# The output stage of a fused block: its last batch in one block of four tiles, or in two of two

**Trace summary.** One profiled execution on the slowest core, in us unless ns is written; L12 is line 12 of the kernel. 1 busy time (PEld: TensorE's weight loads), 2 busy tenths in 40 slices (PEclk: granted clock), 3 DMA queues, 4 the chain that ended last, 5 costly groups with the idle time before them and its releaser, 6 DMA issues. The chain is left out here.

```text
span 1606.7 us, 26822 instructions
## 1 busy us (share of the span) xinstructions
PE 1412.6 (88%) x9991; PEld 848.3 (53%) x9991; DVE 1124.1 (70%) x1457; ACT 948.2 (59%) x1440; POOL 519.7 (32%) x411
## 2 busy tenths in 40 slices
PE   6999996999963975879999999999785999999996
PEld 4455543555441542416676767774232666666663
DVE  6888856577864977577788888875676866556551
ACT  7787833345451864507777777777433866665550
POOL 0122200000031216128999999997410000000000
PEclk9999998999975986969999999999896999999998
DMA  7888760000047339401443535352462966666540
GB/s 231 281 294 287 247 213 33 1 1 1 1 153 287 112 102 229 127 20 38 86 98 75 107 64 107 67 169 56 148 210 99 331 196 233 236 206 205 208 146 25
DMA packets 161651, 230.18 MB, mean 143 GB/s; under 512 B 46172, under 2 KB 79071, under 8 KB 160520
## 3 DMA queue, kind: packets, MB, share of 16 engines
q1 hardware_dynamic: 155704, 202.61, 41.9%
q0 software_dynamic: 5840, 26.14, 4.8%
HBM read 169.62 MB, written 52.59 MB: 138 GB/s over the span
## 5 line engine op out<-in xcount | busy, mean ns | idle before, releaser
L1793 POOL TENSOR_TENSOR t_low<-t_e 128x1024 bf16<-128x1024 f32 x185 | 365.0, 2001 | 50.0 <-ACT t_e L1840 50.0
L1878 DVE TENSOR_REDUCE t_nmax<-t_psM 128x1 f32<-128x1024 f32 x256 | 309.7, 1222 | 75.5 <-PE t_psM L1961 73.6
L1840 ACT ACTIVATE t_e<-t_psE 128x512 f32<-128x512 f32 x512 | 277.9, 595 | 106.2 <-PE t_psE L1983 98.9
L1961 PE MATMUL t_psM<-kst,qst 96*64 96x512 bf16 x1024 | 189.7, 408 | 13.2 <-DVE t_nmax L1878 7.0
L2478 PE MATMUL e_psG<-late_flat,e_w1p 128*128 (+1 forms) x1536 | 171.1, 274 | 15.8 <-DVE e_hT L2422 11.2
L1983 PE MATMUL t_psE<-qst,kst 99*64 99x512 bf16 x1024 | 182.5, 388 | 1.2
L2478 PEld LDWEIGHTS e_psG<-late_flat,e_w1p 128*128 128x128 bf16 x1536 | 150.5, 98 | 36.7 <-DVE e_hT L2422 9.1
L1997 PE MATMUL t_psO<-t_e,vst 128*33 128x512 bf16 x768 | 163.9, 391 | 3.7 <-POOL t_low L1793 3.7
L2493 PE MATMUL e_psO<-e_w2p,e_hT 128*128 128x512 bf16 x768 | 167.1, 379 | 0.0
L1961 PEld LDWEIGHTS t_psM<-kst,qst 96*64 96x64 bf16 x1024 | 88.7, 113 | 77.5 <-DVE t_nmax L1878 34.9
L2493 PEld LDWEIGHTS e_psO<-e_w2p,e_hT 128*128 128x128 bf16 x768 | 75.2, 98 | 88.9
(11 more groups left out here) (281 smaller groups left out, 2371.1 us busy)
## 6 DMA issues: line engine op xcount, KB each, us to landing
piece<-in_L_ffn_w SPq DMA_DIRECT2D x32, 1024.0 KB, 14.0
xres<-in_L_ffn_w SPq DMA_DIRECT2D x32, 1024.0 KB, 14.8
wT<-ternary POOLq DMA_DIRECT2D x8, 1536.0 KB, 24.0
kst<-keys SPq DMA_DIRECT2D x96, 128.0 KB, 3.6
c_rows<-in_ctx SPq DMA_DIRECT2D x8, 1024.0 KB, 8.6
xres<-in_L_ffn_wg SPq DMA_DIRECT2D x8, 1024.0 KB, 5.9
xres<-in_L_ffn_wu SPq DMA_DIRECT2D x8, 1024.0 KB, 6.7
xres<-in_L_ffn_wd SPq DMA_DIRECT2D x8, 1024.0 KB, 6.1
```

The lines of the kernel that those rows point to most:

```text
L1793: nc.gpsimd.tensor_tensor(low[:, low_slot(h, u), :, :], e32[:, slot(h, u), :, :], upper(h, u), ALU.subtract).then_inc(lo_pool, 1)
L1840: nc.scalar.activation(e32[:, slot(h, u), i, :], psE[:, i, :], ACT.Exp, scale=SC).then_inc(expd, 1)
L1878: nc.vector.tensor_reduce(nmax[:, h // G % 2, h % G, u:u + 1], banks_of(place_of_max(b, m)).rearrange("p a t -> p (a t)"), AX_X, ALU.max, ...
L1961: last = nc.tensor.matmul(banks_of(place_of_max(b, m))[side * SIDE:(side + 1) * SIDE, i, :], qst[0:KR, g, h % G, s0:s0 + SIDE], kst[0:KR, ...
```

**Timings so far.**

| what | before |
| --- | --- |
| time, median of 3 runs | 1611.4 us (1607.4 to 1612.32) |
| the profiled execution's own time, span | 1608.41 us, 1606.7 us |
| TensorE (PE) busy over the span | 1412.6 us, 88% |
| VectorE (DVE), ScalarE (ACT) busy | 1124.1 us, 948.2 us |
| output stage, first and last projection start (psG) | 1153.5 us, 1219.0 us |
| first matmul of the expert stage | 1244.81 us |

**Computes.**

```python
ctx = jnp.einsum('bhst,bhtd->bhsd', attn, V)
ctx = ctx.transpose(0, 2, 1, 3).reshape(B, S, D_MODEL)
return ctx @ Wo.T + bo
...
x = x + jnp.tanh(g_xattn[1]) * _L1_xattn_ref(_layernorm(x, axis=-1), ctx_2048, ...)
x = x + jnp.tanh(g_ffn[1]) * _L1_ffn_ref(_layernorm(x, axis=-1), ...)
```

**Change tried.** The tiles come in units: one for each of the first three batches, and two units of two tiles for the last. GpSimd's power, VectorE's update, normalising and low part go by units. TensorE projects tiles 12 and 13, transposes 8 and 9, projects 14 and 15, transposes 10 and 11, and then 12 to 15. VectorE updates 12 and 13 before it copies tile 9; ScalarE copies tile 8, casts 12 and 13, copies 10, casts 14 and 15, and then copies 12 and 14. Helpers that took a batch take a tile.

```diff
+    units = [range(b * QD, (b + 1) * QD) for b in range(LAST)] + [range(LAST * QD, LAST * QD + 2), range(LAST * QD + 2, B * QD)]
...
-                for b in range(B):
-                    q = slice(b * QD, (b + 1) * QD)
-                    pool.wait_ge(veps_ready, b + 1)
+                for i, unit in enumerate(units):
+                    q = slice(unit.start, unit.stop)
+                    pool.wait_ge(veps_ready, i + 1)
                     nc.gpsimd.tensor_tensor(rstd[:, q], veps[:, q], half[:, q], ALU.pow).then_inc(rstd_ready, 1)
...
-                for b in range(B):
-                    x_high(b)
+                for b in range(LAST):
+                    for t in units[b]:
+                        x_high(t)
                     if b + 2 < B:
                         high(b + 2)
-                    x_copy(b)
+                        for t in units[b][::2]:
+                            x_copy(t)
+                for k in range(2):
+                    x_copy(units[LAST - 1][2 * k])
+                    for t in units[LAST + k]:
+                        x_high(t)
+                for k in range(2):
+                    x_copy(units[LAST + k][0])
...
-                for b in range(B):
+                for b in range(LAST):
                     update(b)
                     normalise(b)
                     x_low(b)
                     if b + 2 < B:
                         divide(b + 2)
                         low(b + 2)
-                    x_copy(b)
+                        for t in units[b][1::2]:
+                            x_copy(t)
+                for k in range(2):
+                    update(LAST + k)
+                    x_copy(units[LAST - 1][2 * k + 1])
+                    normalise(LAST + k)
+                    x_low(LAST + k)
+                for k in range(2):
+                    x_copy(units[LAST + k][1])
...
-                project(0)
-                for b in range(B):
-                    if b + 1 < B:
-                        project(b + 1)
-                    transposes(b)
+                for t in units[0]:
+                    project(t)
+                for b in range(LAST - 1):
+                    for t in units[b + 1]:
+                        project(t)
+                    for t in units[b]:
+                        transposes(t)
+                for k in range(2):
+                    for t in units[LAST + k]:
+                        project(t)
+                    for t in units[LAST - 1][2 * k:2 * k + 2]:
+                        transposes(t)
+                for k in range(2):
+                    for t in units[LAST + k]:
+                        transposes(t)
```

More of the change, by code:

```diff
@@ L2130, in high, with x_high, x_copy @@
                                              bias=bias[:, k:k + 1]).then_inc(c_hi, 1)
[L2132 to L2143, removed]
+                def x_high(t):
+                    act.wait_ge(normed, t + 1)
+                    if t >= 4:
+                        act.wait_ge(xposed, t - 3)
+                    nc.scalar.copy(xpair[:, t % 4, 0, :], xn[:, t % 4, :]).then_inc(hi_done, 1)
+                def x_copy(t):
+                    act.wait_ge(xposed, t + 1)
+                    nc.scalar.copy(xe_v[:, t % QD, t // QD, :, :, :],
+                                   psX[:, 0, :, :].rearrange("p r (e s) -> p r e s", s=PER)).then_inc(even_copied, 1)
                 act.wait_ge(o.consts_loaded, 32)
@@ L2167, in low, with update @@
                                                        cpair[:, b % 2, 0, k, :], ALU.add, ALU.subtract).then_inc(c_lo, 1)
-                def update(b):
-                    for t in range(b * QD, (b + 1) * QD):
+                def update(i):
+                    for t in units[i]:
                         dve.wait_ge(projected, t + 1)
@@ L2175, in update, with normalise @@
                         nc.vector.bn_stats(stats[:, t, :], xres[:, t, :]).then_inc(stats_ready, 1)
-                    for t in range(b * QD, (b + 1) * QD):
+                    for t in units[i]:
                         dve.wait_ge(stats_ready, t + 1)
                         nc.vector.bn_aggr(mom[:, t, :], stats[:, t, :]).then_inc(mom_ready, 1)
-                    dve.wait_ge(mom_ready, (b + 1) * QD)
-                    q = slice(b * QD, (b + 1) * QD)
+                    dve.wait_ge(mom_ready, units[i].stop)
+                    q = slice(units[i].start, units[i].stop)
                     nc.vector.tensor_scalar(veps[:, q], mom[:, q, 1], EPS, None, ALU.add).then_inc(veps_ready, 1)
-                def normalise(b):
-                    dve.wait_ge(rstd_ready, b + 1)
-                    for t in range(b * QD, (b + 1) * QD):
+                def normalise(i):
+                    dve.wait_ge(rstd_ready, i + 1)
+                    for t in units[i]:
                         if t >= 4:
@@ L2189, in normalise, with x_low @@
                                                 ALU.subtract, ALU.mult).then_inc(normed, 1)
-                def x_low(b):
-                    for t in range(b * QD, (b + 1) * QD):
+                def x_low(i):
+                    for t in units[i]:
                         dve.wait_ge(hi_done, t + 1)
@@ L2195, in x_low, with x_copy @@
                                                 ALU.subtract).then_inc(lo_done, 1)
[L2197 to L2201, removed]
+                def x_copy(t):
+                    dve.wait_ge(xposed, t + 1)
+                    nc.vector.tensor_copy(xe_v[:, t % QD, t // QD, :, :, :],
+                                          psX[:, 1, :, :].rearrange("p r (e s) -> p r e s", s=PER)).then_inc(odd_copied, 1)
                 low(0)
@@ L2215, in _ @@
                         low(b + 2)
-                    x_copy(b)
+                        for t in units[b][1::2]:
[7 more added lines that the diff above has]
+                    x_copy(units[LAST + k][1])
             @block.tensor
             def _(pe):
[L2220 to L2243, removed]
+                def project(t):
+                    b = t // QD
+                    if t % QD == 0:
+                        pe.wait_ge(c_lo, (b + 1) * KC)
+                    if t >= 4:
+                        pe.wait_ge(updated, t - 3)
+                    n = 0
+                    for ra, rb in ((0, 0), (0, 1), (1, 0)):
+                        for k in range(KC):
+                            nc.tensor.matmul(psG[:, t % 4, :], cpair[:, b % 2, ra, k, t % QD * P:(t % QD + 1) * P],
+                                             woT[:, rb * KC + k, :], start=(n == 0), stop=False)
+                            n += 1
+                    nc.tensor.matmul(psG[:, t % 4, :], o.bones[:, :], o.brows[:, :], start=False,
+                                     stop=True).then_inc(projected, 1)
@@ new lines, in transposes @@
+                def transposes(t):
+                    pe.wait_ge(lo_done, t + 1)
+                    if t >= 2:
+                        pe.wait_ge((even_copied, odd_copied)[t % 2], t // 2)
+                    for r in range(2):
+                        for k in range(KC):
+                            last = nc.tensor.transpose(psX[:, t % 2, r * KC + k, :], xpair[:, t % 4, r, k * P:(k + 1) * P],
+                                                       ident[:, :])
+                    last.then_inc(xposed, 1)
```

**Outcome.** New time over old: 0.9965, so close to no change.

The changed kernel takes 1603.91 us (median of 16 runs, 1598.62 to 1612.17) against 1609.93 us (median of 16, 1606.71 to 1612.32). The ratio is 0.9965 with a 95% interval of 0.9951 to 0.9978, so 5.6 us of 1609.93 (3.5 to 7.9). The fall is 0.35%, and its interval (0.22 to 0.49%) reaches under 0.3%. The forecast was 1605.5 us, within 1600.5 to 1609.5.

The account below looks back on a forecast made before the run. The prediction took a chain through VectorE, handling the last batch as four tiles, to bound the kernel; two pairs and a tail end the stage 5.9 us earlier, so 1611.4 - 5.9 = 1605.5 us, range 1600.5 to 1609.5.

Parts of the forecast that it names:

- VectorE's wait behind the transposes: Last batch: projections complete at 1213.25 us, VectorE free from 1215.15 us, update only at 1222.79 us, after copying the third batch's transposes.
- tail of copies and transposes: After 1228.4 us: ScalarE's copy of tile 12 behind casts, 1.0 us; transposes of 14 and 15, 1.9 us; VectorE's last copy, 0.7 us.
- the first pair's low parts: VectorE, tiles 12 and 13: update, statistics, moments, epsilon, GpSimd wait, normalising and low part end near 1221.8 us.
- the last projection: TensorE: two transposes (1.1 us) and two projections of 3.0 us each, done near 1220.6 us, so the second pair need not wait.
- the second pair's low parts: VectorE, tiles 14 and 15: finds its projections ready and ends its low parts near 1228.4 us.
- the last copy: VectorE's end of the stage: near 1231.5 us where it was 1237.4 us, 5.9 us less.
- moments and epsilon: VectorE, within each pair of the last batch: claimed to take 0.3 us.
- the wait for GpSimd: VectorE, within each pair: 1.12 us, with the 0.69 us copy fitting inside.
- take the first pair at once: VectorE, last batch: the change lets it start the first pair at once instead of copying the third batch's transposes first.
- the lead carries through because TensorE is never idle: Expert stage: TensorE busy 40.67 us of 40.2 us from its first matmul, so the 5.9 us earlier start reaches the end.
- The rival: Finer engine turns and a clock falling in TensorE's shorter bursts delay the second pair, giving 1614 us; slower by over 0.3%: 0.03.

**Why the prediction was right, and what it laid the gain to.**

All distances are from the anchor, VectorE's first update of the third batch, in one trace of each kernel; "stage" is from there to VectorE's last copy. In the kernels of the last three rows one part of the change stands alone or is put back.

| kernel | stage, us | first expert matmul, us | ratio to before (95%) |
| --- | --- | --- | --- |
| before | 33.77 | 41.19 | 1 |
| whole change | 27.43 | 34.82 | 0.9965 (0.9951 to 0.9978) |
| VectorE's order alone | 27.12 | 34.62 | 0.9961 (0.9948 to 0.9975) |
| TensorE's order alone | 33.18 | 40.60 | 0.9998 (0.9984 to 1.0012) |
| whole change, TensorE's order put back | 29.21 | 36.67 | 0.9977 (0.9962 to 0.9993) |

**The main cause.** Before, VectorE's copies of tiles 9 and 11 stood ahead of its update of the last batch, and their transposes stood on TensorE behind all four projections. VectorE was idle for 5.22 us and 1.11 us before these copies, 6.33 us together, while projections it could have used were complete. With the update ahead of the copies, and nothing else changed, the stage was 6.65 us shorter and the kernel took 1602.42 us against 1607.89 us (ratio 0.9961). The whole change shortened the stage by 6.34 us. The Trainium skill (PSUM — Partial Sum Buffer, section "Engine vs sequencer instructions") states that the queues of ScalarE, VectorE and GpSimd are strict first in, first out; the traces agree, as VectorE sat 5.22 us before a copy with its next work ready behind it.

**The path through the stage was named rightly.** The prediction said that VectorE's wait behind the transposes bounds this stretch, and that VectorE takes the update at once when the order allows it. With the change the update of the last batch began 11.46 us after the anchor where it had begun 19.17 us after it.

**The steps of the sum.** The prediction followed VectorE through two pairs of tiles and a tail of copies and transposes. With the 1.21 us taken off by which this execution ran later, the first pair's low parts ended at 1221.7 us (forecast 1221.8), the last projection at 1220.6 us (forecast 1220.6), the second pair's low parts at 1228.2 us (forecast 1228.4) and the last copy at 1231.1 us (forecast near 1231.5). Within a pair two terms missed against each other: moments and epsilon took 0.50 us (forecast 0.3) and the wait for GpSimd 0.81 us with the copy in it (forecast 1.12), so a pair took 6.60 us (forecast 6.7). The power itself took 0.70 us for two tiles where it took 1.01 us for four. The tail was oversized, and its sum is not consistent: its terms, 1.0, 1.9 and 0.7 us, are 3.6 us one after the other, which from 1228.4 us gives 1232.0 us and a gain of 5.4 us, not the 1231.5 and 5.9 that stand in the forecast. Measured, 2.84 us passed between the last low part and the end, because ScalarE's copy of tile 12 started at 1228.52 us, 0.9 us before VectorE's low parts ended at 1229.42 us. So the stage gained 6.34 us, 0.4 us more than the 5.9 us of the forecast.

**What failed: the credit given to the pairs.** The prediction let VectorE "take the first pair at once" and built its sum pair by pair, as if the block had to be split for it. The split is not needed. VectorE's order alone gave a stage of 27.12 us, and its time cannot be told from that of the whole change. In both, VectorE has hardly a wait between the third batch's low parts and its copy of tile 13 (0.90 us idle with the whole change, 0.79 and 0.18 us with VectorE's order alone), so what is left there is its own work, which the halves do not shorten. With the pairs a copy runs inside each wait for GpSimd's power, and 0.22 us of the former 1.12 us stay idle. In the one block with VectorE's order alone, the copies of tiles 9 and 11 and a wait of 0.79 us between them fill 1.99 us from the end of the epsilon to normalising, against 0.81 us in each of the two pairs and a wait of 0.23 us in each for ScalarE. TensorE's new order gains next to nothing by itself (a stage of 33.18 us, with a 5.83 us wait before the copy of tile 11 in place of the two), and with the halves it is worth 1.8 us of stage, since a copy of tile 9 then stands between the pairs and waited 1.99 us without it.

**What failed: that the lead carries through because TensorE is never idle.** The prediction took TensorE's lack of idle time in the first 40 us of the expert stage for the rest, and did not ask at which clock TensorE would run. The lead reached the expert stage whole (6.37 us at the first matmul). Then the first 192 projections took longer in the changed kernel, at a mean granted clock of 0.88 where it was 0.94 before (the first line is of the kernel before), and the lead was 4.96 us when the second expert's projections began:

```profile
1244.81 22.53 PE L2478 MATMUL e_psG<-late_flat,e_w1p 128*128 x192 [4.67 <-DVE e_w1p L2414]
1239.65 23.94 PE L2502 MATMUL e_psG<-late_flat,e_w1p 128*128 x192 [4.67 <-DVE e_w1p L2438]
```

From the fifth expert on TensorE does wait, once in each of the last four experts (2.39, 2.89, 3.01 and 2.86 us before; 1.51, 2.85, 1.19 and 2.79 us with the change), for a VectorE that has waited for a store of the output. Both lines are of the kernel before:

```profile
1421.70 1.41 DVE L2437 SCALAR_TENSOR_TENSOR e_outs<-e_psO,gates,e_base 128x512 f32<-128x512 f32 x2 [8.31 <-DMA out<-e_outs]
1425.97 10.65 PE L2478 MATMUL e_psG<-late_flat,e_w1p 128*128 x96 [2.39 <-DVE e_hT L2422]
```

The chain that ended last runs there through SyncE's DMA issues and a store of 18.88 us, and these too came earlier by about 6 us (the store started at 1536.84 us before and at 1531.96 us after, which is 6.09 us by distance from the anchor). So TensorE's shorter waits took back most of what the clock had cost, and the lead was 6.11 us when the last expert's second half of projections began. By this chain it was the transfers that carried the lead there, and not a TensorE that is never idle. At the end of the span the lead was 4.51 us (403.08 us from the anchor before, 398.57 us after). The chain of what ended last, of the kernel before and of the changed one:

```profile
1560.29 10.64 PE e_psG L2478 x96
```

```profile
1555.39 12.31 PE e_psG L2502 x96
```

The same 96 matmuls took 1.67 us longer in the changed kernel, and no wait followed that could take it back. The windows of 25 us about them show the granted clock, the third number from the end, at 1.00 before and 0.93 after:

```profile
1548.62:1573.62 25.00, 22.14 (x191) 18.39 (x190) 9.41 (x12) 11.81 (x25) 0.00 (x0) 1.00 0.16 61
```

```profile
1549.83:1574.83 25.00, 22.16 (x155) 15.78 (x154) 10.29 (x13) 8.65 (x18) 0.00 (x0) 0.93 0.14 53
```

This loss is read from single profiled executions. The timed gain of 5.6 us (3.5 to 7.9) holds both 6.3 us and 4.5 us, so its size in a typical run stays open. That the forecast of 5.9 us lies so near to 5.6 us is in part luck: the stage gained more than forecast, and the expert stage carried less of it to the end.

**The rival.** The way to a slower kernel, finer turns and a clock that falls in short bursts of TensorE, did not come about in the stage: with the pairs, the projections between 1214.62 and 1221.76 us ran as fast as before (2.76 us for 12 matmuls). A lower clock did cost 1.4 us in the first expert's projections, far less than the 8.5 us that it would have taken to reach 1614 us.

**What to carry to other kernels.**

In a kernel like this one, before splitting a block into finer units, look at the idle time ahead of each instruction of an in-order engine and at what stood ready behind it: moving one instruction group over another gave here all that three edits together gave. Work whose input stands late in another engine's queue (copies of transposes behind projections) belongs behind work whose input is ready, best into a wait that is there anyway, as the copy of tile 9 went under the power on GpSimd. A split brings its own order needs with it: the halves without the matching order on TensorE gave back 1.8 us of stage. And an engine that is never idle in the first part of the next stage does not show that it bounds the rest: look at the later experts too.

**What the runs showed of the hardware that was not expected.**

The last expert's second half of projections, 96 matmuls behind a wait of 2.7 to 2.9 us, took 12.31 us in the profiles of the three kernels whose stage is shorter by over 4 us (the whole change, VectorE's order alone, and the change with TensorE's order put back), and 10.64 us in the profiles of the other two (the kernel before, and TensorE's order alone). With VectorE's order alone the granted clock of the 25 us about it was 0.93 as well, and with TensorE's order alone 1.00:

```profile
1548.44:1573.44 25.00, 22.24 (x155) 15.67 (x154) 10.30 (x13) 8.64 (x18) 0.00 (x0) 0.93 0.14 52
```

```profile
1549.88:1574.88 25.00, 22.23 (x191) 18.37 (x190) 9.59 (x13) 11.73 (x25) 0.00 (x0) 1.00 0.16 61
```

The wait ahead of them was alike in both groups (2.86 us before, 2.79 us with the whole change). Elsewhere in the expert stage 96 such matmuls took 10.65 us behind a wait of 3.05 us (VectorE's order alone, fifth expert) and 12.32 us behind one of 2.85 us (the whole change, sixth expert), so the length of the wait alone does not tell the two apart. A mean of 0.93 over the stretch is a mix of the two levels, 2.4 and 1.2 GHz. The Trainium skill (TensorE: Matmul & The Clock Gate, "Part 1: The HAM clock gate") says that a gate sets TensorE's clock by how busy it has recently been; that in the expert stages of the five traces every group of projections at a lower clock stands behind a wait agrees. Why it fell in one group and not in the other was not tried, and with one profile of each kernel the grouping may be chance.
